# Softmax maxima six chunks later, two VectorE operations moved, and score pairs in every step of an attention and mixture-of-experts kernel

## The edit

- `LAG` goes from 3 to 9: the maxima of item u + 2 run from chunk 9 of step u to chunk 8 of step u + 1. Their turn goes to another PSUM bank (`ps_p`), and ScalarE issues the two transfers of the rows in two chunks, 11 and 13, instead of both in one.
- Attention steps issue scores in pairs, as expert steps did.
- GpSimd splits q and k of an item one step later, in the middle of its order, which is changed as a whole.
- VectorE loses two operations in each attention step. GpSimd multiplies the output weights with the gate row (`woga`), so the gate product on the result goes; ScalarE's copy of the turned tokens gives their sum (`accum_out`).
- The load of an expert's second weights is issued ahead of the stores of the same step. Modulation rows are loaded one item a step instead of all 16 at the start.
- Nearly all slots have other numbers.

The diff, cut to its core:

```diff
@@ -57,8 +57,7 @@
 UF = B * TOPK
 U = UA + UF
 SA, CA, GA, SB, CB, GB = range(6)
-LAG = 3
-MOD_ROWS = (0, 1), (1, 4), (4, B)
+LAG = 9
 GG = B // 2
 RING = 4
 STORES = 2 * len(RUNS)
@@ -72,23 +71,23 @@
 
 
 SLOTS_A = {
-    "v": 0, "last quad": 1, "context back": 2, "max turn": 5, "context turn": 7, "h turn": 8, "q, k": 11,
-    "out": 13, "x turn": 14,
-
-    "x norm": 0, "context": 1, "max row": 4, "max lanes": 7, "h out": 7, "context out": 11, "q out": 11,
-    "k out": 12, "x out": 14,
-
-    "vx": 1, "divide": 3, "h sums": 4, "h norm": 6, "norm": 7, "x sums": 12, "residual": 13, "sums": 15,
-    "sums join": 15, "token sums": 15,
+    "last quad": 1, "context back": 4, "context turn": 6, "v": 7, "h turn": 9, "max turn": 10, "q, k": 10,
+    "out": 12, "x turn": 15,
+
+    "x norm": 0, "context": 3, "context out": 8, "h out": 9, "max row": 11, "even lanes": 11, "q out": 11,
+    "odd lanes": 13, "k out": 13, "x out": 15,
+
+    "norm": 1, "h sums": 4, "divide": 5, "vx": 7, "h norm": 7, "x sums": 11, "residual": 14, "sums": 15,
+    "sums join": 15,
 }
 SLOTS_F = {
-    "last quad": 1, "v": 2, "context back": 2, "x turn": 4, "max turn": 6, "hidden 0": 6, "context turn": 7,
-    "q, k": 10, "hidden 1": 10, "out": 15, "ffn 0": 15, "ffn 1": 15,
-
-    "context": 1, "x out": 4, "max row": 7, "context out": 7, "max lanes": 9, "relu 0": 9, "q out": 11,
-    "k out": 13, "relu 1": 13,
-
-    "last residual": 0, "norm": 3, "vx": 5, "divide": 5, "last join": 6, "last norm": 9, "residual": 15,
+    "last quad": 0, "v": 0, "context back": 3, "x turn": 3, "q, k": 7, "hidden 0": 8, "context turn": 9,
+    "max turn": 10, "hidden 1": 10, "out": 11, "ffn 0": 14, "ffn 1": 15,
+
+    "context": 1, "x out": 3, "q out": 8, "relu 0": 9, "context out": 9, "max row": 10, "even lanes": 11,
+    "relu 1": 11, "odd lanes": 13, "k out": 14,
+
+    "last residual": 0, "norm": 1, "last join": 4, "vx": 5, "divide": 8, "last norm": 9, "residual": 14,
     "sums join": 15,
 }
 
@@ -158,6 +157,7 @@
         self.stack = kind(3) if has(3) else None
         self.prep = kind(4) if has(4) else None
         self.ahead = kind(5) if has(5) else None
+        self.mods = kind(6) == 'a' and (phase is not None or 0 <= u + 6)
         self.post = kind(-1) if has(-1) else None
         self.ffn = kind(-2) if has(-2) else None
         self.tail = kind(-3) if has(-3) else None
@@ -321,14 +322,14 @@
         ps_m = pb("ps_m")
         ps_p = pb("ps_p")
         ps_f = pb("ps_f")
-        mT = ps_m[0:2 * NH, 0:S // 2].bitcast(BF16)
+        mT = ps_p[0:2 * NH, S:S + S // 2].bitcast(BF16)
 
 
         s_x = [sem(f"s_x{i}") for i in range(2)]
         s_c = sem("s_c")
         s_w = sem("s_w")
         s_modst = sem("s_modst")
-        s_mod = [sem(f"s_mod{i}") for i in range(len(MOD_ROWS))]
+        s_mod = sem("s_mod")
         s_const = sem("s_const")
         s_cleared = sem("s_cleared")
         s_zero = sem("s_zero")
@@ -412,12 +413,15 @@
             sp.wait_ge(s_modr, 1)
             sp.dma_start(mod_s, mrows[:].rearrange("b r d -> b (r d)")).then_inc(s_modst, 16)
             sp.wait_ge(s_modst, 16)
-            for i, (lo, hi) in enumerate(MOD_ROWS):
-                for b in range(lo, hi):
-                    sp.dma_start(mod[:, b].rearrange("p r d -> p (r d)"),
-                                 mod_s[b:b + 1, :].broadcast_to([P, 6 * D])).then_inc(s_mod[i], 16)
-                if i == 1:
-                    sp.dma_start(x[:, 4:B], xv[:, 4:B]).then_inc(s_x[1], 16)
+
+            def load_mod(b):
+
+                ge(sp, s_mod, 16 * b)
+                sp.dma_start(mod[:, bass.ds(b, 1)].rearrange("p b r d -> p (b r d)"),
+                             mod_s[bass.ds(b, 1), :].broadcast_to([P, 6 * D])).then_inc(s_mod, 16)
+
+            load_mod(0)
+            sp.dma_start(x[:, 4:B], xv[:, 4:B]).then_inc(s_x[1], 16)
 
             def expert(v):
                 return sp.value_load(prow[0:1, bass.ds(v, 1)], min_val=0, max_val=E - 1)
@@ -462,14 +466,13 @@
             def body(f):
                 u, m = f.u, f.m
                 a, n = u + 3, (m + 3) % 2
+                if f.post == 'f':
+                    load_wp(u - 1 - UA, (m + 1) % 2, (m + 3) % RING)
                 if f.stack:
                     sp.wait_ge(s_parts, a + 1)
                     alone(sp)
                     ge(sp, s_stack, 32 * (a - 1))
                     store(n, 0)
-                if f.post == 'f':
-                    load_wp(u - 1 - UA, (m + 1) % 2, (m + 3) % RING)
-                if f.stack:
                     store(n, 1)
                 if f.ahead == 'f':
                     load_wq(u + 5 - UA, (m + 1) % 2)
@@ -482,6 +485,8 @@
                     for which, stack in enumerate((qst, kst)):
                         lanes = qk_s[which, n].rearrange("(r l) i s -> (l i) r s", r=PAIRS)
                         sp.dma_start(stack[(m + 3) % RING][:], lanes).then_inc(s_stack, 16)
+                if f.mods:
+                    load_mod(u + 6)
                 if f.tail == 'f' and f.ts == 1:
                     sp.wait_ge(s_fin, u - 2 - UA)
                     sp.dma_start(ov[:, bass.ds(f.tb, 1)].rearrange("p b t d -> p (b t) d"), y[:]).then_inc(s_y, 16)
@@ -541,17 +546,30 @@
 
                 def split():
 
-                    pool.wait_ge(s_qk, p + 1)
-                    first, second, third = (parts[:, m % 2, :, i] for i in range(PARTS))
+                    pool.wait_ge(s_qk, u + 4)
+                    first, second, third = (parts[:, (m + 3) % 2, :, i] for i in range(PARTS))
                     ch.link(g.tensor_tensor(rem[:], qk[:], first, ALU.subtract))
                     ch.link(g.tensor_tensor(second, qk[:], first, ALU.subtract))
                     g.tensor_tensor(third, rem[:], second, ALU.subtract).then_inc(s_parts, 1)
 
+                def ahead_residual():
+
+                    pool.wait_ge(s_h, p + 1)
+                    ch.link(g.tensor_tensor(z1[:], h[:], bc(arow[:, 1]), ALU.add))
+                    ch.link(g.tensor_tensor(z1[:], z1[:], modrow(f.pb, GA), ALU.mult))
+                    alone(pool)
+                    g.tensor_tensor(at(x, f.pb), z1[:], at(x, f.pb), ALU.add).then_inc(s_z, 1)
+                first_steps = isinstance(u, int) and u < 0
+                if f.stack and first_steps:
+                    split()
+                if f.scores == 'a':
+                    ge(pool, s_op, u - 1)
+                    alone(pool)
+                    g.tensor_tensor(woga[:, m % 2], aw[:, 3 * D:4 * D], mod[:, bass.ds(u, 1), GA, :].rearrange("p b d -> p (b d)"),
+                                    ALU.mult).then_inc(s_woga, 1)
                 if f.prep == 'a':
-                    if isinstance(u, int):
-                        for i, (lo, hi) in enumerate(MOD_ROWS):
-                            if p == lo:
-                                pool.wait_ge(s_mod[i], 16 * (hi - lo))
+                    pool.wait_ge(s_mod, 16 * (p + 1))
+                    alone(pool)
                     if isinstance(u, int) and u == -4:
                         pool.wait_ge(s_w, 80)
                     if isinstance(u, int) and u == 0:
@@ -561,15 +579,27 @@
                     ge(pool, s_xn, p)
                     ch.link(g.tensor_tensor(h[:], xh[:], modrow(f.pb, CA), ALU.mult))
                     g.tensor_tensor(h[:], h[:], modrow(f.pb, SA), ALU.add).then_inc(s_h, 1)
+                if f.prep == 'a':
+                    if not first_steps:
+                        ahead_residual()
                     rsqrt("h", p + 1)
-                    pool.wait_ge(s_h, p + 1)
-                if f.tail == 'f':
-                    rsqrt("f", u - 2 - UA)
+                    if first_steps:
+                        ahead_residual()
+                if f.stack and not first_steps:
+                    split()
                 if f.prep == 'f':
                     pool.wait_ge(s_xTe, f.pb + 1)
                     ge(pool, s_vp, p)
                     alone(pool)
                     g.tensor_copy(hT[:], h2T[:, bass.ds(f.pb, 1)].rearrange("p b s -> p (b s)")).then_inc(s_hTf, 1)
+                if f.ffn == 'f':
+                    v, r = z - UA, (m + 2) % RING
+
+                    ch.link(g.tensor_tensor(nb[:], rows[:, r, R_N1B - 1], rows[:, r, R_L2B - 1], ALU.add))
+                    pool.wait_ge(s_xh2, z + 1)
+                    ge(pool, s_x3, v)
+                    ch.link(g.tensor_tensor(yres[:], xh2[:], bc(rows[:, r, R_N1W - 1]), ALU.mult))
+                    g.tensor_tensor(yres[:], yres[:], bc(nb[:]), ALU.add).then_inc(s_yres, 1)
                 if f.ffn == 'a':
 
                     pool.wait_ge(s_xh2, z + 1)
@@ -578,14 +608,16 @@
                     ch.link(g.tensor_tensor(h2t[:], xh2[:], modrow(f.fb, CB), ALU.mult))
                     alone(pool)
                     g.tensor_tensor(h2t[:], h2t[:], modrow(f.fb, SB), ALU.add).then_inc(s_h2, 1)
-                if f.ffn == 'f':
-                    v, r = z - UA, (m + 2) % RING
-
```

(68 more changed lines are left out.)

## The program it belongs to

```python
mod = (_silu(L0_c) @ L0_wmod).reshape(L0_c.shape[0], 6, 1, -1)
sa, ca, ga, sb, cb, gb = (mod[:, 0], mod[:, 1], mod[:, 2], mod[:, 3], mod[:, 4], mod[:, 5])
ga = (2 * (ga >= 0) - 1) * jnp.maximum(jnp.abs(ga), 0.25)
gb = (2 * (gb >= 0) - 1) * jnp.maximum(jnp.abs(gb), 0.25)
h = _layernorm(x, axis=-1) * (1 + ca) + sa
x = x + ga * _L0_attn_ref(h, ...)      # h + out_proj(softmax(q k^T / sqrt(8)) v), q, k, v from layernorm(h)
h = _layernorm(x, axis=-1) * (1 + cb) + sb
x = x + gb * _L0_ffn_ref(h, ...)
# _L0_ffn_ref, x being its input:
gate_logits = x.mean(axis=1) @ gate_w.T + gate_b
_, top_idx = jax.lax.top_k(gate_logits, K)
gate_weights = jax.nn.softmax(gate_logits, axis=-1)
expert_outs = ...                      # layernorm(x + attention(x)), then layernorm(x + ffn(x)), for each expert
return jnp.einsum('be,ebsd->bsd', gate_weights * mask, expert_outs)
```

## Baseline

| | before |
|---|---|
| device time, median of 3 | 929.32 us (929.32 to 929.95) |
| the profiled execution: its time, its span | 927.94 us, 926.1 us |
| busy: PE / DVE / ACT / POOL | 84% / 77% / 69% / 60% |
| mean granted TensorE clock | 0.978 of full |
| store of q, k parts to HBM (192 KB), median to landing | 2.0 us |
| load of one item's modulation rows (384 KB), median to landing | 7.3 us |

### Its profile

How to read it: one execution, slowest core, us unless ns; L and a number is a source line. 1 busy time by engine, 2 the same in 40 slices (tenths; PEclk the granted TensorE clock), 3 DMA queues, 4 the chain that set the end, 5 groups by cost and what they waited for, 6 DMA issues and landing times.

```text
span 926.1 us, 27217 instructions
## 1 busy us (share of the span) xinstructions
PE 780.1 (84%) x8012; PEld 430.1 (46%) x8012; DVE 715.9 (77%) x1794; ACT 634.8 (69%) x1350; POOL 552.0 (60%) x829
## 2 busy tenths in 40 slices
PE   1378788888878788799999999999999999998973
PEld 0123343343434344455555555655655655554552
DVE  3187999998878789688888888788788788797531
ACT  1216778787767677677877877877877877877740
POOL 4655667676644334356666666666666657655454
PEclk9999999999989999899999999999999999999996
DMA  6943342433433345556656656756656657654210
GB/s 189 318 127 109 115 128 91 138 94 114 125 95 117 116 138 154 175 169 179 197 176 185 206 162 189 208 159 193 200 157 200 197 151 205 191 159 139 87 56 6
DMA packets 189942, 141.55 MB, mean 153 GB/s; under 512 B 9508, under 2 KB 178596, under 8 KB 189876
## 3 DMA queue, kind: packets, MB, share of 16 engines
q1 hardware_dynamic: 187604, 139.43, 50.0%
q10 hardware_dynamic: 2272, 1.31, 0.5%
HBM read 99.50 MB, written 40.42 MB: 151 GB/s over the span
## 4 chain that ended last, share of the span: by engine, by line
POOL 34%; issue 26%; PE 19%; DVE 13%; POOLq 3%; DMA 2%; ACT 2%; SPq 0%; DVEq 0%; ACTq 0%
DVE nmax L824 6%; PE ps_c L925 5%; PE ps_t L951 4%; POOL parts L547 4%; POOL rem L546 4%; POOL z L594 2%; POOL z L593 2%; PE ps_m L1040 2%; POOL resid L613 2%; POOL h2t L587 2%; POOL h2t L588 2%; PE ps_f L1055 2%; POOL rstd_r L540 2%; PE ps_s L955 1%; POOL z L602 1%
## 5 line engine op out<-in xcount | busy, mean ns | idle before, releaser
L824 DVE TENSOR_REDUCE nmax<-ps_s 128x2 f32<-128x512 f32 x768 | 504.7, 681 | 86.5 <-PE ps_s L955 84.3
L651 ACT ACTIVATE prob<-ps_t 128x512 f32<-128x512 f32 x768 | 429.8, 600 | 119.7 <-PE ps_t L951 113.1
L951 PE MATMUL ps_t<-qst,kst 64*128 64x256 bf16 x1536 | 267.2, 276 | 61.9 <-DVE nmax L824 56.4
L955 PE MATMUL ps_s<-kst,qst 64*128 64x256 bf16 x1536 | 274.6, 282 | 9.3 <-DVE nmax L824 5.3
L925 PE MATMUL ps_c<-prob,vx 128*32 128x256 f32 x3072 | 210.3, 392 | 0.0
L951 PEld LDWEIGHTS ps_t<-qst,kst 64*128 64x128 bf16 x1536 | 97.4, 94 | 237.6 <-DVE nmax L824 110.9
L925 PEld LDWEIGHTS ps_c<-prob,vx 128*32 128x32 f32 x3072 | 83.0, 110 | 68.4 <-issue 31.7
L955 PEld LDWEIGHTS ps_s<-kst,qst 64*128 64x128 bf16 x1536 | 96.6, 95 | 24.2 <-DVE nmax L824 14.1
L546 POOL TENSOR_TENSOR rem<-qk,parts 128x512 f32<-128x512 f32 x48 | 55.8, 1162 | 51.9 <-ACT parts L708 51.9
L1055 PE MATMUL ps_f<-y1T,wp 128*128 128x256 f32 x256 | 73.1, 410 | 5.9 <-ACT hid L685 4.6
L533 POOL TENSOR_TENSOR veps_f<-mv_f,epsc 128x2 f32<-128x2 f32 x32 | 6.2, 195 | 114.6 <-DVE mv_f L763 114.6
(11 more groups left out here) (129 smaller groups left out, 1150.9 us busy)
## 6 DMA issues: line engine op xcount, KB each, us to landing
qst<-qk_s SPq DMA_DIRECT2D x48, 512.0 KB, 3.9
kst<-qk_s SPq DMA_DIRECT2D x48, 512.0 KB, 5.1
wp<-wp_d SPq DMA_DIRECT2D x32, 579.0 KB, 4.2
qk_s<-parts SPq DMA_DIRECT2D x96, 192.0 KB, 2.0
qk_s<-parts SPq DMA_DIRECT2D x96, 128.0 KB, 2.0
rows<-row_d SPq DMA_DIRECT2D x32, 384.0 KB, 4.7
wq<-wq_d SPq DMA_DIRECT2D x32, 193.0 KB, 3.0
mod<-mod_s SPq DMA_DIRECT2D x16, 384.0 KB, 7.3
```

The lines of the kernel that those rows point to most:

```text
L651: a.activation(prob[:, c % 8], ps_t[c % 2][:], ACT.Exp, scale=SCALE).then_inc(s_exp, 1)
L824: ve.tensor_reduce(nmax[:, (m if c >= LAG else m + 1) % 2, :, j], ps_s[c % 2][:].rearrange("p (t k) -> p t k", t=NT), AX.X, ALU.max, negat ...
L951: scored = te.matmul(ps_t[c % 2][:, t * S:(t + 1) * S], kst[m][rows_o, r, t * P:(t + 1) * P], qst[m][rows_o, r], start=True, stop=True)
L955: last = te.matmul(ps_s[c % 2][:, t * S:(t + 1) * S], qst[i][rows_o, r, t * P:(t + 1) * P], kst[i][rows_o, r], start=True, stop=True)
```

## Timing with the edit

Run time went up by 7.4%.

| | before | after |
|---|---|---|
| device time, median | 929.32 us (927.36 to 929.95) | 997.32 us (995.92 to 998.55) |
| ratio | | 1.074, 95% interval 1.0722 to 1.0758 |
| span of the profiled execution | 926.1 us | 995.6 us |
| mean granted TensorE clock | 0.978 | 0.945 |
| busy: PE / DVE / ACT / POOL | 84 / 77 / 69 / 60% | 81 / 77 / 65 / 56% |

A forecast was written before the change was run, and what follows sets the result against it. VectorE was taken to pace attention steps and TensorE expert steps. Gains of 10 (attention), 4 (start-up), 4 (both ends) and 3 (experts) summed to 21 us, giving 908 us, range 892 to 925.

The forecast's parts named there:

- Experts: Expert steps: same work, paired before as well; earlier expert weights and other slots close some TensorE idle, 3 us over 32 steps.
- Attention: Attention steps: VectorE sets the pace and loses two operations, 0.82 us in each of 16 steps; 13 us, counted as 10.
- Start-up: At the start: spreading the queued modulation rows lets the first q, k store land sooner than 6.33 us; about 4 us gained.
- Six chunks fewer of maxima alone at the front and of scores alone at the end: Both ends of the kernel: maxima start six chunks later, so fewer chunks run alone; 4 us gained for both ends.
- The strongest way to the other side: Rows of maxima leave at chunks 11 and 13; 0.8 us waits in all 48 steps cost 38 us: 946 us; slower 0.09.

## Review

### Why the prediction was wrong

**The main cause of the 68 us.** In expert steps VectorE's first normalising product, a tensor_scalar from SBUF to SBUF, was moved from chunk 3 to chunk 1, and GpSimd's split of q and k from the end of its step to the start: the two came to lie on each other. The pair of products then took 2.38 us instead of 0.60, TensorE stood 1.7 us in each step for it at the turn that follows (its transpose of the product, which ScalarE then copies back), and the expert steps took 41 us more. With only the slots of the product (to chunk 3) and of the turn and its copy (to chunk 4) put back, the kernel took 965.2 us instead of 997.3: 32 us of the 68, and the 31 expert steps 535.8 us instead of 568.1. With product and turn left where the change put them and the split moved behind GpSimd's other work, the pair took 0.59 us and TensorE's wait for it was gone, although the kernel as a whole became slower (1065.5 us) by a new wait of ScalarE for the split. And a clash put into the kernel before, by the product in chunk 1 and the split behind GpSimd's last rsqrt, made it 979.5 us instead of 928.7; there TensorE stood for the maxima behind the product.

The Trainium skill's page "SBUF — State Buffer", section "Who interferes with whom", says that VectorE and GpSimd share one pair of SBUF ports, that tensor_scalar and cast between SBUF tensors can take it, when their operands meet certain conditions, and then one engine fully blocks until the other's instruction ends, and that a tensor_reduce never contends on trn2. The trace agrees: the products end 0.08 us behind the split's pieces, at 615.57 and 616.80; the maxima beside the same split stay at 0.68 us; and the small cast of the maxima took 0.55 us beside the split, in seven attention steps, where it takes 0.17 to 0.18 us alone.

**The clock made it dearer.** After some of these pauses the granted clock fell to half. One-microsecond windows of the changed kernel, from the middle of such a pause:

```profile
652.00:653.00 1.00, 0.00 (x0) 0.00 (x0) 1.00 (x2) 0.18 (x1) 1.00 (x2) 1.00 0.96 378
653.00:654.00 1.00, 0.95 (x5) 0.95 (x6) 1.00 (x2) 0.11 (x1) 0.77 (x3) 0.57 0.66 251
654.00:655.00 1.00, 1.00 (x9) 0.55 (x9) 0.28 (x3) 0.46 (x1) 0.92 (x2) 0.50 1.05 316
655.00:656.00 1.00, 1.00 (x14) 0.36 (x14) 0.84 (x2) 0.88 (x2) 1.00 (x3) 0.50 0.77 269
656.00:657.00 1.00, 1.00 (x18) 0.30 (x12) 0.78 (x2) 0.21 (x1) 0.90 (x3) 0.72 0.60 194
657.00:658.00 1.00, 1.00 (x14) 0.74 (x11) 0.57 (x1) 0.60 (x2) 0.00 (x0) 1.00 0.00 0
```

TensorE was idle (0.00) in the microsecond before, then ran at 1.2 instead of 2.4 GHz for some 3.4 us. A step with such a fall takes about 19.55 us, one without 18.06. Twelve of the expert steps behind the first had one: an estimate of 18 us (12 x 1.5) of the 32. A step without a fall went from 18.06 to 17.5 us with the slots put back, and the mean clock of the expert steps was 1.00 again, from 0.96.

**Step by step.**

- *Experts: the same work as before, so nothing lost, and 3 us gained from TensorE's idle time.* This is the step that failed most: they lost 41 us. The operations were indeed the same. I priced them by engine totals, put nothing for where they fall in time, and did not lay GpSimd's new order beside VectorE's new slots, though both stood in the diff. (The idle time itself was read nearly right: 2.1 us in two steps, where all 31 steps give 2.3.)
- *Attention: VectorE sets the pace, and two operations of together 0.82 us a step leave it: 10 us gained.* The operations went, but 15 steps took 20.5 us more. The product of the h norm rose from 346 to 878 ns (median), since GpSimd's split, or the residual that it prepares ahead, now runs beside it. Two of them make 1.1 us a step, more than the 0.82 us taken away. And VectorE's load is not what an attention step costs. The 94% busy that the prediction read is that of one stretch of 34 us; from 75 to 370 us it was 88% before. In the run with that clash gone and the loads held it was 80%, and ordinary steps took 16.3 to 16.8 us, what they took before.
- *Start-up: 4 us gained by spreading the modulation rows.* The mechanism held: the first store of q and k landed 2.1 us after its issue instead of 7.3, and the first stack load was issued at 35.95 us instead of 40.52. The gain did not arrive. The maxima now start in chunk 9 of their step and not in chunk 3, so the first of them ran at 50.4 us instead of 46.5, the first scores at 74.6 instead of 75.2, and the first residual at 106.6 instead of 105.6.
- *Six chunks fewer of maxima alone at the front and of scores alone at the end: 4 us gained for both.* Neither end shows it. The first scores came 0.5 us earlier with the term above included, and the end from the last residual took 3.8 us more, not less; why is open.
- *The strongest way to the other side: rows of maxima that land too late for chunk 0 of the next step, 946 us.* The wait exists, in attention steps. In the changed kernel the rows' second transfer was issued at 199.40 us and the scores started only at 204.73, behind a megabyte of stack loads:

```profile
199.40 0.62 ACTq L683 DMA_DIRECT2D qst<-mrow  x1
```

```profile
198.66 0.37 SPq L487 DMA_DIRECT2D qst<-qk_s  x1
199.08 0.67 SPq L487 DMA_DIRECT2D kst<-qk_s  x1
200.05 0.82 SPq L420 DMA_DIRECT2D mod<-mod_s  x1
```

```profile
204.73 0.28 PE L962 MATMUL ps_t<-qst,kst 64*128 64x256 bf16 x1 [3.10 <-DMA qst<-mrow]
```

  But it was rare in the changed kernel (3.1 us from 75 to 250 us). Holding the stack loads in attention steps until the rows had landed made the median 6.5 us less, at the edge of the spread of the runs. It was the right kind of danger and not the main cause of this outcome. When, on top of a kernel whose expert steps had the product in chunk 4, the attention steps were freed of their clash without holding the loads, the wait grew to 20.3 us in the same 175 us, and the time did not change: 990.3 us beside 991.5.

**What is left.** With the clash gone in both kinds of step and the loads held, the kernel took 949.6 us, 21 us over the one before. Its profiled execution was 24 us over. Of that, the expert steps have 9.9 us (536.7 against 526.8), the attention steps 8.3 us (261.0 against 252.7). The rest lies between the two kinds of step and behind the last residual, 2.9 and 3.8 us as in the changed kernel. How much of the attention steps' 20.5 us each mended part had is not settled, since attention steps of the same code took 273.2 to 280.0 us in different runs. Of the attention steps' share some 6 us is one long step, 22.6 us against 16.6. There VectorE stands in the changed kernel with nothing released to it, at a turn of the attention loop:

```profile
184.16 1.29 DVE L842 TENSOR_REDUCE nmax<-ps_s 128x2 f32<-128x512 f32 x2 [4.61 <-issue]
```

The stall is there with the loads held too (4.7 us), and not in the kernel before. A small transfer of the instruction queue starts within it, at 182.2 us, and two more at 184.6 and 187.0, so VectorE may have waited for instructions; no run tested it. Which of the other new slots makes up the rest of the expert steps' loss is open too. It is not idle time of TensorE. These are the 31 expert steps of the run with all of it mended:

```profile
385.53:922.25 536.72, 505.57 (x5210) 296.17 (x5203) 419.47 (x1044) 403.13 (x839) 325.26 (x482) 0.99 0.54 167
```

TensorE is idle for 31.2 us, less than in the kernel before (35.0), and busy for 505.6 us instead of 491.8 at the same clock of 0.99. The same matmuls, in other places of the step, cover more time (the profile models where a matmul ends); no run took these slots back one by one. Nor did a run undo the late maxima or the pairs of attention steps alone.

### What to carry to other kernels

When an order or a slot changes on one engine, write the other engine's instructions of the same stretch beside it: VectorE's SBUF-to-SBUF tensor_scalar and GpSimd's long operations must not meet, or each of the former takes as long as the rest of the latter, here 1.8 us a step. A slot that frees one engine has to be tried against who waits for it: two of the moves that were meant to remove the clash did so, and the kernel was hardly faster or slower, by a wait of ScalarE for the split and one of TensorE for a turn that stood too close behind. And where TensorE paces the step, look at the granted clock behind each pause: here a fall behind a pause of 1.7 us made the step another 1.5 us longer.

### What the runs showed of the hardware that I had not expected

- Two 128x128 f32 products of VectorE: 0.60 us with GpSimd idle, 2.38 us beside its 1.16 us operations; the profile counts the waiting as busy, so VectorE looked 49 us busier with fewer instructions.
- The granted clock fell to 0.50 after some of TensorE's pauses for the product and not after others of nearly the same length: the pause that ended at 653.05 us (1.77 us) was followed by a fall, the one that ended at 634.91 us (1.69 us) was not.
- Two transfers of 8 KB each were issued by ScalarE while SyncE issued 1 MB of stack loads, and just ahead of a load of 384 KB. The scores that waited for them started 4.7 us after the second one's issue had ended.
